# Reordering the attention turn of an attention and expert kernel, with the third query part written by VectorE

**Trace summary.** One profiled execution on the slowest core, in us unless ns is written; L12 is line 12 of the kernel. 1 busy time (PEld: TensorE's weight loads), 2 busy tenths in 40 slices (PEclk: granted clock), 3 DMA queues, 4 the chain that ended last, 5 costly groups with the idle time before them and its releaser, 6 DMA issues.

```text
span 365.8 us, 8665 instructions
## 1 busy us (share of the span) xinstructions
PE 336.9 (92%) x2711; PEld 251.1 (69%) x2711; DVE 252.1 (69%) x721; ACT 190.2 (52%) x359; POOL 252.2 (69%) x506
## 2 busy tenths in 40 slices
PE   6888699899888988999999999999999999999982
PEld 3776456566655656579999999999975466555572
DVE  4788789989898987546555653444485476677686
ACT  2686668897888887544555555555543111100100
POOL 6467488777777767425666567787793677777774
PEclk9999969999999999999999999999999999999998
DMA  8950244544594557589988864577975344444444
GB/s 250 229 148 2 89 134 144 162 140 141 169 252 148 162 184 212 164 262 237 354 268 269 258 215 154 183 244 244 336 240 189 101 121 131 131 121 130 129 126 132
DMA packets 73036, 66.81 MB, mean 183 GB/s; under 512 B 9053, under 2 KB 68701, under 8 KB 72993
## 3 DMA queue, kind: packets, MB, share of 16 engines
q1 hardware_dynamic: 66433, 49.30, 44.9%
q0 software_dynamic: 6144, 16.79, 14.6%
q10 hardware_dynamic: 416, 0.18, 0.3%
HBM read 36.78 MB, written 29.23 MB: 180 GB/s over the span
## 4 chain that ended last, share of the span: by engine, by line
PE 76%; DVE 12%; ACT 6%; issue 4%; POOL 1%; DVEq 0%; POOLq 0%
PE bank L665 16%; PE bank L604 15%; PE bank L690 10%; PE bank L624 7%; PE bank L639 5%; PE bank L530 4%; PE bank L555 4%; DVE xall L1110 4%; PE bank L418 3%; PE bank L437 3%; PE bank L406 2%; PE bank L487 2%; DVE xall L1347 1%; PE bank L538 1%; ACT xall L872 1%
## 5 line engine op out<-in xcount | busy, mean ns | idle before, releaser
L1525 POOL DMA_INDIRECT xs_d<-spare,slot_i x64 | 64.6, 1010 | 27.0 <-PE bank L487 7.2
L1617 POOL DMA_INDIRECT wall<-y_d,y_row x64 | 62.7, 979 | 24.5 <-issue 18.9
L665 PE MATMUL bank<-xall,spare 128*128 x508 | 63.8, 278 | 0.0
L1301 DVE TENSOR_TENSOR spare<-bank,spare 64x512 f32<-64x512 f32 (+1 forms) x64 | 44.1, 689 | 27.9 <-ACT spare L913 27.0
L1552 POOL COPY spare<-wall 128x256 f32 x127 | 49.9, 416 | 17.9 <-PE bank L665 10.0
L665 PEld LDWEIGHTS bank<-xall,spare 128*128 128x128 f32 x508 | 59.4, 192 | 2.1
L604 PE MATMUL bank<-xnT,xall 128*128 128x512 f32 x128 | 57.3, 594 | 0.0
L926 ACT ACTIVATE spare<-bank 128x512 f32<-128x512 f32 (+1 forms) x62 | 33.7, 593 | 26.8 <-PE bank L690 18.8
L604 PEld LDWEIGHTS bank<-xnT,xall 128*128 128x128 f32 x128 | 24.1, 190 | 25.1 <-issue 24.4
L889 ACT ACTIVATE xall<-bank 128x512 f32<-128x512 f32 x16 | 9.5, 597 | 59.6 <-PE bank L604 59.6
L872 ACT ACTIVATE xall<-bank 128x512 f32<-128x512 f32 x64 | 36.2, 598 | 7.3 <-PE bank L487 5.8
(11 more groups left out here) (174 smaller groups left out, 630.8 us busy)
## 6 DMA issues: line engine op xcount, KB each, us to landing
y_d<-spare SPq DMA_DIRECT2D x31, 512.0 KB, 3.8
wall<-in_wg SPq DMA_DIRECT2D x16, 256.0 KB, 3.5
wall<-in_wu SPq DMA_DIRECT2D x16, 256.0 KB, 4.4
wdn<-in_wd SPq DMA_DIRECT2D x16, 256.0 KB, 4.3
spare<-xs_d SPq DMA_DIRECT2D x32, 128.0 KB, 3.4
small<-xs_d SPq DMA_DIRECT2D x32, 128.0 KB, 3.2
wall<-in_x SPq DMA_DIRECT2D x4, 512.0 KB, 5.5
base_d<-spare SPq DMA_DIRECT2D x16, 128.0 KB, 3.3
```

The costliest lines, as they stand in the source:

```text
L665: ins = pe.matmul(up_bank_of(G)[:, j * P:(j + 1) * P], wcur[i % NW][:, c * 2 * F:(c + 1) * 2 * F], x_half[c][:, bass.ds(o, P)], start=c == ...
L1301: ins = dve.tensor_tensor(hT[G % 2][half, 0:n], up_bank_of(G)[F:P, 0:n], sg[0:F, 0:n], ALU.mult)
L1525: pool.indirect_dma_start(out=xs_d, out_offset=bass.IndirectOffsetOnAxis(ap=slot_i[:, T, k:k + 1], axis=0), in_=x_n[b][:, t, :], in_offset ...
L1617: pool.indirect_dma_start(out=yk[:, T, k, :], out_offset=None, in_=of, in_offset=bass.IndirectOffsetOnAxis(ap=y_row[:, T, k:k + 1], axis=0 ...
```

**Old kernel.**

| what | before |
|---|---|
| time, median of three | 366.73 us |
| profiled execution, span | 365.8 us |
| TensorE busy (matmuls) | 336.9 us, 92% |
| VectorE busy | 252.1 us, 69% |
| ScalarE busy | 190.2 us, 52% |
| GpSimd busy | 252.2 us, 69% |
| attention turns, from the first row maxima to the last turn's | about 41 to 150 us of the span |

**Computes.**

```python
xn = layernorm(x)                                  # x: (4, 512, 256)
q = rope((xn @ Wq) by 16 heads of 16); k = rope(xn @ Wk); v = xn @ Wv   # one key/value head
scores = q @ k.T * hd**-0.5 + mask                 # causal window of 64
attn = softmax(scores) @ v                         # then @ Wo + bo
top 4 of 64 experts by (xn @ router_w + router_bias); gates = softmax, renormalised over the 4
routed = sum over the 4 of gate * ((silu(xn @ wg[e]) * (xn @ wu[e])) @ wd[e])
shared = sum over 2 of (silu(xn @ swg) * (xn @ swu)) @ swd
out = x + attention + routed + shared
```

**Modification.**

- VectorE's second subtraction of a query tile writes its result as bf16 straight into the third part; ScalarE's third cast goes away, and one of the two buffers for what is left with it.
- On TensorE, the second stack of the next tile comes right behind the first two score groups; the fourth score group comes ahead of the maxima's transpose (`place`); the projection of the turns from the third on comes behind the scores and no longer ahead of them; the two `weigh` come behind `place`, with the key stack between them.
- On ScalarE, the copy of `attention` comes behind both of the first two exponentials, and the copy of a projection behind all four.
- On VectorE, x is added a turn later: `add_x(T-3)` between the subtraction and `tokens`, in place of `add_x(T-2)` at the end of the turn.

```diff
@@ -215,7 +215,7 @@
     qrow = [ar.take(H * (SROWS + MROWS), bf16).rearrange("p (h n) -> p h n", h=H) for _ in range(2)]
     qtok = [r[:, :, 0:SROWS].rearrange("p h (c d) -> p h c d", d=HD) for r in qrow]
     rope = [ar.take(H * 2 * ROT).rearrange("p (h i d) -> p h i d", h=H, i=2) for _ in range(2)]
-    rest = [ar.take(H * HD).rearrange("p (h d) -> p h d", d=HD) for _ in range(2)]
+    rest = ar.take(H * HD).rearrange("p (h d) -> p h d", d=HD)
     SCORES_AT = ar.o // D
     NQ = 3
 
@@ -333,7 +333,7 @@
 
 
     AHEAD = (2,)
-    LATE_TILES = (((3,), (), (4, 5), (6,)), ((7,), (), (), (8,))) + tuple(((), (), (t,), ()) for t in range(9, NT))
+    LATE_TILES = (((3,), (), (4, 5), (6,)), ((7,), (), (), (8,))) + tuple(((), (), (), (t,)) for t in range(9, NT))
     late_tile = lambda T, i: LATE_TILES[T][i] if T < len(LATE_TILES) else ()
     proj_bank = lambda T: bank[5 if T in (4, 6) else 7]
 
@@ -424,7 +424,7 @@
                 pe.wait_ge(s["c16"], 16)
                 pe.wait_ge(s["fill"], 1 + 2)
             if i == 0:
-                pe.wait_ge(s["q_part"], 3 * T + 3)
+                pe.wait_ge(s["q_left"], 2 * T + 2)
             if T == 0 and i == 0:
                 wide_free()
                 wide_reader.append((s["q_out"], 2))
@@ -731,27 +731,24 @@
             if T:
                 scores(T - 1, 0, 0)
                 scores(T - 1, 0, 1)
+            if T + 1 < NT:
+                stack(T + 1, 1)
             if T > 1:
                 attention(T - 2)
             if T:
                 scores(T - 1, 1, 0)
-                for t in late_tile(T, 3):
-                    project(t)
+                scores(T - 1, 1, 1)
+            for t in late_tile(T, 3):
+                project(t)
             place(T)
-            if T:
-                scores(T - 1, 1, 1)
-            else:
-                for t in late_tile(T, 3):
-                    project(t)
+            if 0 < T < NT - 1:
+                weigh(T - 1, 0)
+            if T + 2 < NT:
+                stack_k(T + 2)
+            if 0 < T < NT - 1:
+                weigh(T - 1, 1)
             if T == EXPERT_ROW:
                 expert_row()
-            if T + 2 < NT:
-                stack_k(T + 2)
-            if T + 1 < NT:
-                stack(T + 1, 1)
-            if 0 < T < NT - 1:
-                weigh(T - 1, 0)
-                weigh(T - 1, 1)
             if 1 < T < NT - 1:
                 project_out(T - 2)
 
@@ -850,8 +847,8 @@
                     act.wait_ge(s["q_T"], 2 * (T - 2) + 2)
                 act.wait_ge(s["roped"], T + 1)
             else:
-                act.wait_ge(s["q_left"], 2 * T + part)
-            source = q if part == 0 else rest[part - 1]
+                act.wait_ge(s["q_left"], 2 * T + 1)
+            source = q if part == 0 else rest
             act.activation(qt[:, :, first:first + n, :], source.unsqueeze(2).to_broadcast([P, H, n, HD]),
                            ACT.Copy).then_inc(s["q_part"], 1)
 
@@ -952,8 +949,6 @@
                 cast(0, 0)
             if T == 8:
                 cast(0, 1)
-            if T == 10:
-                cast(0, 2)
             if T == 12:
                 cast(1, 0)
             if T == 13:
@@ -965,7 +960,6 @@
         copy_kv(B - 1)
         copy_logits(0)
         copy_q(AHEAD[0])
-        cast(1, 2)
         copy_logits(1)
 
         for T in range(NT):
@@ -983,18 +977,16 @@
                 copy_q(t)
             if T:
                 scores(T - 1, 0, 0)
+                scores(T - 1, 0, 1)
             if T > 1:
                 attention(T - 2)
             if T:
-                scores(T - 1, 0, 1)
                 scores(T - 1, 1, 0)
                 scores(T - 1, 1, 1)
             for t in late_tile(T, 3):
                 copy_q(t)
             if T + 1 < NT:
                 stack(T + 1, 1)
-            if T + 2 < NT:
-                cast(T + 2, 2)
             if T == 0:
                 act.wait_ge(s["c32"], 16)
                 act.activation(unread[:, :], ident[:, 0:1], ACT.Exp)
@@ -1098,11 +1090,11 @@
 
         def leave(T, part):
             q, qt = qk[:, T, 0:H, :], qtok[T % 2]
-            dve.wait_ge(s["q_part"], 3 * T + part + 1)
+            dve.wait_ge(s["q_part"], 2 * T + part + 1)
             if part:
                 dve.wait_ge(s["q_left"], 2 * T + 1)
-            dve.tensor_tensor(rest[part], q if part == 0 else rest[0], qt[:, :, QPARTS.index(part), :],
-                              ALU.subtract).then_inc(s["q_left"], 1)
+            dve.tensor_tensor(qt[:, :, QPARTS.index(2), :] if part else rest, rest if part else q,
+                              qt[:, :, QPARTS.index(part), :], ALU.subtract).then_inc(s["q_left"], 1)
 
         def maxima(T, w):
             for e in range(2):
@@ -1156,7 +1148,7 @@
         def turn(b):
             if b == 0:
 
-                dve.wait_ge(s["q_part"], 3 * NT)
+                dve.wait_ge(s["q_part"], 2 * NT)
                 dve.wait_ge(s["k_T"], NT)
                 dve.wait_ge(s["weighted"], QB * (NT - 2))
             elif b == FIRST:
@@ -1386,6 +1378,8 @@
             maxima(T, 0)
             if T + 2 < NT:
                 leave(T + 2, 0)
+            if T > 2:
+                add_x(T - 3)
             if T > 1:
                 tokens(T - 2)
             for _ in range(steps[0]):
@@ -1403,8 +1397,6 @@
                 near(T + 1)
             if T:
                 output(T - 1)
-            if T > 1 and T < NT - 1:
-                add_x(T - 2)
 
         turn(0)
         add_x(NT - 3)
```

**After the run.** New time over old: 0.994, so faster.

The changed kernel takes 364.27 us (median), the kernel before 366.62 us in the same comparison: a ratio of 0.994 (95% interval 0.9916 to 0.9965). It is faster by 2.4 us, where about 6 us had been forecast; the median lies at the upper end of the range of 357.0 to 364.5 us. One of the changed kernel's eight executions took 1109.0 us and is left out of the ratio; without it the median is 364.15 us. The profiled execution took 364.63 us, with a span of 363.3 us.

A forecast was written before the change was run, and what follows sets the result against it. The prediction took the ring of one attention turn through TensorE and VectorE as the bound. Gains of 2.8 us early and 3.6 us later, together 6.4 us, led to 360.5 us, 8 times in 10 between 357.0 and 364.5.

The forecast's parts named there:

- the sum: The prediction's total gain over the attention turns: 2.8 us from 7 early turns plus 3.6 us from 6 later, together 6.4 us.
- wait for a late exponential: In early turns, TensorE stands before the third score group for ScalarE's exponential; the second stack was to fill this wait.
- wait before the maxima's transpose: In later turns, TensorE stands 0.3 to 0.4 us there; the fourth score group ahead was to give VectorE longer.
- the wait for the output projection: In later turns, VectorE waits 0.34 us before adding x; this was to leave the end of its turn.
- most of the wait for the maxima: Later turns: with the 0.34 us output projection wait, counted as 0.6 us gained in each of 6 turns.
- the ring: One attention turn's loop through TensorE and VectorE, coming round every 7.48 us while projections are made, every 7.06 us later.
- the floor: TensorE's own work per attention turn, about 6.8 us early and 6.25 us later, taken as the shortest turn possible.
- a mean of VectorE's idle time: In the attention turns, VectorE was said to be idle 3.11 us of 20 early and 2.63 us later, so not full.
- 0.4 us in each of 7 early turns, 2.8 us: The sum's early part: about 0.4 us gained in each of 7 early turns, 2.8 us.
- The forecast's bad case: ScalarE's second stack copy delays next maxima 0.5 us in 7 turns; x's addition takes back the later gain: 370 us.
- The term of 3.6 us for six later turns: The sum's later part: 0.6 us gained in each of 6 later turns, 3.6 us.

**Why the prediction was right in its sign and wrong in its size.**

**The main cause.** The change gained 2.4 us (366.62 to 364.27 us) and not the 6.2 us forecast (366.73 to 360.5 us). The largest part of what is missing lies in the turns with a projection, where VectorE's routing work took the freed time. Of the 6.4 us that the sum added up the profiled turns gained 3.23 (118.53 to 115.30 us); of the 3.17 us missing there, 1.98 lie in turns 2 to 8, 1.05 in turns 9 to 14 and 0.14 in turns 0 and 1. VectorE copies the near keys for the next maxima behind the turn's routing pieces, in one list. The reordering shortened TensorE's work between the maxima's transpose and the next maxima, so TensorE came to them while VectorE was still routing and waited for that copy in seven turns, 6.1 us in all: 3.3 us at the ends of turns 0 and 1, 2.4 us in four of turns 3 to 8, 0.3 us in one later turn. Before the change it waited 1.2 us in one turn. With nothing but that copy put ahead of the routing, turns 3 to 13 kept their length (79.30 us, after 79.22): TensorE then waited 4.6 us one step later for the same VectorE. With the copy ahead and 3.8 us of routing work left out, turns 3 to 8 fell from 45.21 to 42.94 us, or 7.16 us per turn. That is seen in one profile each; the medians of the two kernels, 360.82 and 360.44 us, don't differ clearly.

**Right: the waits of the turns could be removed.** The prediction said that TensorE's wait for a late exponential and its wait before the maxima's transpose would go. They went: before, TensorE stood 3.6 us in 13 stops for the exponentials and 2.1 us in 6 stops before the transpose; neither is among its waits in the changed kernel's profile. A turn with a projection and light routing takes 7.09 us after 7.48, the 0.4 us that the sum had for each.

**Right in part: the addition of x.** The prediction put the later turns' gain down to the wait for the output projection, which left the end of VectorE's turn with the addition, and to most of the wait for the maxima. With x put back at the end of VectorE's turn, and all else as in the change, the kernel took 367.19 us, 2.9 us more, and a little more than before the change (ratio 1.0027, 1.0011 to 1.0043). So that wait had been on the ring. But of the 2.55 us that turns 9 to 14 had gained only 1.18 went back; the other 1.37 us came with the rest of the change. Turns 3 to 8, where the sum had put none of it, lost 1.68 us.

**Wrong: the floor.** This is the step that failed: the sum took TensorE's own work per turn, about 6.8 us, for the floor, and a mean of VectorE's idle time, 3.1 us of 20, for room enough. The mean mixes turns. In the changed kernel one turn with 6.05 us of VectorE work takes 7.09 us, those with 7.53 and 7.46 us take 8.05 and 8.29 us. So the term "0.4 us in each of 7 early turns, 2.8 us" measured 0.82 us in turns 2 to 8 (53.68 to 52.86 us): three of the seven were longer, by 0.05 to 0.45 us, and the other four gained 0.31 to 0.64 us. The forecast's bad case named a wait of the next maxima, but for ScalarE's copy of the stack. It was VectorE's copy of the keys.

**Too large: the later turns.** The term of 3.6 us for six later turns measured 2.55 us (42.22 to 39.67 us). Four of them gained 0.55 to 0.63 us each, as forecast. One with two routing pieces gained 0.25 us, with a wait of 0.33 us for the near copy; one gained nothing: its output projection now waited 0.48 us for VectorE to set free the bank that holds the experts' row, a wait that the kernel before didn't have. That this took its gain wasn't tried.

**Not in the sum: the first turns.** Turn 0 grew by 1.13 us (11.50 to 12.63 us) and turn 1 shrank by 0.99. In turn 0 the transpose of the maxima now stands behind a projection, VectorE's list starts its 2 us of routing later, and the wait for the near copy at its end grew from 1.2 to 1.9 us. With the near copy ahead, turns 0 to 2 took 27.94 us for 30.13, and the kernel 360.82 us, close to the 360.5 forecast, but by luck: turns 3 to 14, all but one of those that the forecast spoke of, were no shorter for it, and turn 2 was longer by 1.08 us. Part of those 2.19 us is the granted clock. Turn 1 ran at 0.83 in the changed kernel's profile and at 1.00 with the near copy ahead, and TensorE was busy in it for 7.61 and 6.52 us:

```profile
43.02:53.16 10.14, 7.61 (x67) 5.13 (x67) 7.54 (x29) 6.94 (x12) 8.42 (x12) 0.83 0.37 119
...
40.97:49.05 8.08, 6.52 (x66) 4.17 (x67) 7.26 (x33) 7.41 (x12) 5.33 (x7) 1.00 0.37 117
```

In all eight profiles turns 0 to 2 took 27.94 to 28.46 us where turn 1 ran at 1.00, and 30.13 to 30.60 us where it ran at 0.71 to 0.84.

**Not tried: the cast.** ScalarE's busy time fell from 190.2 to 181.7 us; the prediction gave that no weight, and no run took the cast away alone.

**Open.** The medians and the profiled turns don't agree to better than about 1.5 us. With the near copy ahead in the first two turns alone the turns took 113.52 us, with it ahead everywhere 113.13 us, yet the medians were 362.49 and 360.82 us; the expert stage behind the turns, with the same lists, took 117.3 and 115.9 us in the two profiles. One stop of TensorE of 0.50 us, for which the profile names no releaser, is part of that; what sets the rest wasn't tried. How far the wait of 1.87 us at the end of turn 0 brought the lower clock of turn 1 with it, and how far that is chance, isn't separated.

**What to carry to other kernels.**

Before taking an engine's mean idle time for room, split the stretch at the loop's turns and set each turn's length beside the work of every engine in it: a side task that visits some turns only makes its engine the limit there. When a reordering lets one engine come round sooner, list what it needs first in the next turn and where that stands in the other engine's list; an operation that others wait for belongs ahead of work that nobody waits for. If moving it only shifts the wait to the next operation of the same engine, that engine's work sets the turn, and it has to be cut or spread.

**What the runs showed of the hardware.**

- The granted clock fell behind short waits in the first turns, and not in every profile. In the changed kernel's profile TensorE was busy for 0.75 and 0.98 us of two stretches of 2 us around its wait of 1.87 us, and then ran at 0.50, the lower of its two levels (1.2 GHz):

```profile
40.00:42.00 2.00, 0.75 (x4) 0.21 (x2) 1.41 (x7) 1.58 (x3) 0.00 (x0) 1.00 0.00 0
42.00:44.00 2.00, 0.98 (x10) 0.90 (x11) 1.86 (x11) 1.20 (x2) 0.38 (x1) 0.88 0.25 69
44.00:46.00 2.00, 2.00 (x14) 1.59 (x14) 0.26 (x1) 0.77 (x2) 1.80 (x3) 0.50 0.84 263
46.00:48.00 2.00, 1.03 (x14) 0.83 (x12) 1.59 (x7) 1.81 (x4) 1.69 (x3) 0.77 0.19 70
```

  In the profile of the kernel before it was 0.50 from 46 to 52 us. With the near copy ahead the clock stayed at 1.00 there, in the changed kernel and in the kernel before, which still had waits of 1.16 and 1.80 us; so waits of this length alone don't decide it. Over 19 executions of the kernel before the mean clock ranged from 0.985 to 0.998. The Trainium skill, "TensorE: Matmul & The Clock Gate", section "What's actually happening", says that the number of matmuls at the lower clock varies from run to run of one kernel; the spread of the mean clock over these executions agrees.
- VectorE's subtraction with a bf16 result took 0.44 us on average over 16 records of the changed kernel, the one with an f32 result 0.42 us over 16, so the third part came at almost no cost there.
- VectorE works its list strictly in order: the near copy stood at 91.02 us behind 2.7 us of routing and ran right behind the copy of the maxima (at 85.40 and 85.26 us, in the same turn) once it was put ahead. The Trainium skill, "Perfetto Trace Analysis", section "Tensor Engine Instruction (MATMUL, LD_WEIGHTS)", calls VectorE strict first in, first out; the trace agrees.
